# Router picks from raw logits of x1, ranks scanned per partition, and a gather list that is released alone

## The diff under test

The router weights are centred once, by a product with the matrix (1/C - identity); the logits are products of x1 itself, whose transposes alternate with the last output products. The picks are made on logits that are not divided by the deviation, before the exponentials; the two ranks are scans over each partition's one-hots, and TensorE counts only the eight totals per partition. The gates are computed after the slots. The list of gather rows is formed from PSUM directly and has a semaphore of its own; the one-hots of the tiles' experts and the scatter list come behind it. ScalarE squares after its copies. GpSimd's multiplication of the rows stays as it is.

```diff
+            v.memset(centre_c[:, :], 0.0).then_inc(s_rwk, 1)
+            dve.wait_ge(s_rwk, 1)
+            for b in range(B):
+                half = slice(b * C, (b + 1) * C)
+                v.tensor_scalar(centre_c[half, half], ident[half, half], -1.0 / C, None, ALU.add).then_inc(s_rwk, 1)
...
+            dve.wait_ge(s_rwc, 1)
+            v.tensor_copy(rw_c[:, :], ps[:, 4, 0:2 * E]).then_inc(s_rwk, 1)
             dve.wait_ge(s_std, 1)
             link(v.reciprocal(per_row(3), per_row(3)))
...
             variance(LN_GROUPS - 1, LN_GROUPS)
+            dve.wait_ge(s_lg, 8)
+            def first_of(onehot):
+                link(v.reduce_max(best, cand, axis=AX_X))
+                link(v.tensor_tensor(onehot, experts, each(best), ALU.is_equal))
+            link(v.reduce_max(best, logits, axis=AX_X))
+            link(v.tensor_tensor(shifted, logits, each(best), ALU.subtract))
+            link(v.scalar_tensor_tensor(cand, shifted, 0.0, experts, ALU.is_equal, ALU.mult))
+            first_of(pick1)
+            link(v.scalar_tensor_tensor(rest, pick1, NEVER, shifted, ALU.mult, ALU.add))
+            link(v.reduce_max(best, rest, axis=AX_X))
+            link(v.tensor_tensor(cand, rest, each(best), ALU.is_equal))
+            link(v.tensor_tensor(cand, cand, experts, ALU.mult))
             dve.wait_ge(s_std, 2)
             v.reciprocal(deviation[:, :], per_row(3)).then_inc(s_dev, 1)
-            dve.wait_ge(s_dev, 1)
-            dve.wait_ge(s_lg, 8)
-            link(v.tensor_tensor(probs, ps[:, 3, :].rearrange("p (h e) -> p h e", e=E), each(deviation[:, :]), ALU.mult))
-            link(v.reduce_max(first_, probs, axis=AX_X))
-            v.tensor_tensor(probs, probs, each(first_), ALU.subtract).then_inc(s_mx, 1)
-            dve.wait_ge(s_ex, 1)
-            link(v.reduce_sum(total, probs, axis=AX_X))
-            link(v.reciprocal(total, total))
-            link(v.tensor_tensor(probs, probs, each(total), ALU.mult))
...
-            dve.wait_ge(s_cnt, 2)
+            first_of(pick2)
+            link(v.tensor_tensor(both_bf, pick1, pick2, ALU.add))
             dve.wait_ge(m_tz, 1)
             for e in range(E):
-                ins = v.tensor_tensor_scan(incl[:, :, e], ps[:, 3, :].rearrange("p (h e) -> p h e", e=E)[:, :, e],
-                                           zeros[:, 0:H], 0.0, ALU.add, ALU.add)
+                ins = v.tensor_tensor_scan(incl[:, :, e], both_bf[:, :, e], zeros[:, 0:H], 0.0, ALU.add, ALU.add)
             link(ins)
-            link(v.tensor_tensor(offs, incl, ps[:, 3, :].rearrange("p (h e) -> p h e", e=E), ALU.subtract))
-            link(v.tensor_tensor(offs, offs, ps[:, 2, :].rearrange("p (h e) -> p h e", e=E), ALU.add))
+            v.tensor_copy(tot_bf[:, :], incl[:, H - 1, :]).then_inc(s_tot, 1)
+            dve.wait_ge(s_dev, 1)
+            v.tensor_tensor(rest, shifted, each(deviation[:, :]), ALU.mult).then_inc(s_mx, 1)
...
+            dve.wait_ge(s_cnt, 2)
...
-            link(v.tensor_scalar(start, start, float(TILE), None, ALU.mult))
-            link(v.tensor_tensor(offs, offs, start.unsqueeze(1).to_broadcast([P, H, E]), ALU.add))
+            link(v.scalar_tensor_tensor(base, start, float(TILE), ps[:, 2, 0:E], ALU.mult, ALU.add))
+            link(v.scalar_tensor_tensor(offs, incl, -1.0, base.unsqueeze(1).to_broadcast([P, H, E]), ALU.add, ALU.add))
...
+            dve.wait_ge(s_ex, 1)
+            v.reduce_sum(total, rest, axis=AX_X)
+            link(v.tensor_tensor(offs, both_bf, rest, ALU.mult))
+            link(v.reduce_sum(picked, offs, axis=AX_X))
+            link(v.scalar_tensor_tensor(total, total, EPS_GATE, picked, ALU.mult, ALU.add))
+            link(v.reciprocal(total, total))
+            v.tensor_tensor(rows[:, :, 2 * C:ROW], offs, each(total), ALU.mult).then_inc(s_rows, 1)
...
             dve.wait_ge(s_inv, HK // HK_BATCH)
-            link(v.tensor_copy(sorted_f, ps[:, 4, 0:NHI]))
...
+            v.tensor_scalar(p_of, sorted_i, FLOAT_MANTISSA - LOG_P, P - 1, ALU.logical_shift_right, ALU.bitwise_and)
+            link(v.tensor_scalar(h_of, sorted_i, FLOAT_MANTISSA, 255, ALU.logical_shift_right, ALU.bitwise_and))
+            link(v.scalar_tensor_tensor(token, p_of, float(H), h_of, ALU.mult, ALU.add))
+            v.tensor_scalar(gather_idx[:, :, :].rearrange("p t q -> p (t q)"), token, float(-H_BIAS), 0.0,
+                            ALU.add, ALU.max).then_inc(s_gi, 1)
...
             v.tensor_tensor(scatter_idx[:, :, :].rearrange("p t q -> p (t q)"), token, trash, ALU.add).then_inc(s_idx, 1)
+            note(v.tensor_tensor(tile_onehot[:, :, :], tile_f.unsqueeze(2).to_broadcast([P, NT, E]), ...))
...
# TensorE
+            pe.wait_ge(s_rwk, 3)
+            t_.matmul(ps[:, 4, 0:2 * E], centre_c[:, :], rw_d[:, :], start=True, stop=True).then_inc(s_rwc, 1)
...
-                if t % 2 == 0:
-                    pe.wait_ge(s_cen, LN_GROUPS + t // 2 + 1)
+                pe.wait_ge(s_x1, t + 1)
                 for i in range(4):
                     h = 8 * t + 2 * i
                     ins = t_.transpose(ps[:, t % 2, i * P:(i + 1) * P],
-                                       ln2[:, h:h + 2, :].rearrange("p h c -> p (h c)"), ident[:, :])
+                                       x1[:, h:h + 2, :].rearrange("p h c -> p (h c)"), ident[:, :])
...
+            for g in range(5):
+                o_products(g)
+            for t in range(8):
+                x1_transposes(t)
+                if t + 5 < 8:
+                    o_products(t + 5)
+                if t >= 1:
+                    router_logits(t - 1)
...
-            t_.matmul(ps[:, 2, :], before[:, :], picks, start=True, stop=True).then_inc(s_cnt, 1)
-            t_.matmul(ps[:, 3, :], ones[:, :], picks, start=True, stop=True).then_inc(s_cnt, 1)
+            pe.wait_ge(s_tot, 1)
+            t_.matmul(ps[:, 2, 0:E], before[:, :], tot_bf[:, :], start=True, stop=True).then_inc(s_cnt, 1)
+            t_.matmul(ps[:, 2, E:2 * E], ones[:, :], tot_bf[:, :], start=True, stop=True).then_inc(s_cnt, 1)
# ScalarE
             for g in range(LN_GROUPS):
-                squares(g, LN_GROUPS)
                 for t in (2 * g, 2 * g + 1):
...
+                squares(g, LN_GROUPS)
...
-            a.activation(route_mem[:, 0:8, :], route_mem[:, 0:8, :], ACT.Exp).then_inc(s_ex, 1)
-            w2_copies(3)
+            a.activation(route_mem[:, 32:40, :], route_mem[:, 32:40, :], ACT.Exp).then_inc(s_ex, 1)
             for gr in range(LN_GROUPS):
                 act.wait_ge(s_rx, gr + 1)
                 a.copy(group(rows, gr)[:, :, C:2 * C], group(rows, gr)[:, :, 0:C]).then_inc(s_ry, 1)
+            w2_copies(3)
# GpSimd
-            pool.wait_ge(s_idx, 1)
+            pool.wait_ge(s_gi, 1)
             for t in range(UNROLL):
                 gather(t)
...
+                if t == 0:
+                    pool.wait_ge(s_idx, 1)
```

More of the change, by code:

```diff
@@ L57 @@
 EPS_CONV, EPS_FFN, EPS_GATE = 1e-6, 1e-5, 1e-9
+NEVER = -3e38
 assert LAST >= 2 and UNROLL == 2 * RING and HK % HK_BATCH == 0 and 2 * TILE == BANK and TAIL <= TP and NCH == 2 * PAIRS and CH == NCH - 1
@@ L159, in metaformer_kernel @@
         rw_d = sb("rw_d", [P, 2 * E])
+        centre_c = sb("centre_c", [P, P])
+        rw_c = sb("rw_c", [P, 2 * E])
         bias = sb("bias", [P, 3])
@@ L176, in metaformer_kernel @@
         rank_e = sb("rank_e", [P, E])
+        tot_bf = sb("tot_bf", [P, E], BF16)
         exp_n = sb("exp_n", [P, 4, E])
@@ L227, in metaformer_kernel @@
         s_ex = sem("exponentials")
-        s_m = sem("picks_ready")
+        s_tot = sem("partition_totals")
         s_cnt = sem("ranks_counted")
+        s_gi = sem("gather_indices_ready")
+        s_rwc = sem("router_weights_centred")
+        s_rwk = sem("router_weights_kept")
         s_rows = sem("gates_ready")
@@ L656, in _ @@
             variance(LN_GROUPS - 1, LN_GROUPS)
-            dve.wait_ge(s_std, 2)
-            v.reciprocal(deviation[:, :], per_row(3)).then_inc(s_dev, 1)
-            dve.wait_ge(s_dev, 1)
             def temp(i):
@@ L666, in each @@
                 return ap.unsqueeze(2).to_broadcast([P, H, E])
-            probs, cand, pick1, pick2, rest, both_bf, offs, incl = (temp(i) for i in range(8))
+            shifted, cand, pick1, pick2, rest, both_bf, offs, incl = (temp(i) for i in range(8))
             both_bf = both_bf.rearrange("p h e -> p (h e)").bitcast(BF16)[:, 0:H * E].rearrange("p (h e) -> p h e", e=E)
             experts = rank_e[:, :].unsqueeze(1).to_broadcast([P, H, E])
-            first_, p1, p2, total = (stat[:, i, :] for i in range(4))
+            logits = ps[:, 3, :].rearrange("p (h e) -> p h e", e=E)
@@ L672, in _ @@
+            best, total, picked = (stat[:, i, :] for i in range(3))
             dve.wait_ge(s_lg, 8)
-            link(v.tensor_tensor(probs, ps[:, 3, :].rearrange("p (h e) -> p h e", e=E), each(deviation[:, :]), ALU.mult))
-            link(v.reduce_max(first_, probs, axis=AX_X))
```

(64 more changed lines are left out.)

## The program it belongs to

```python
x = x + L0_conv_ref(_ln_c(x), ...)         # g * einsum('bijk,bikl->bijl', a, b) @ Wo + bo
t = _to_tokens(x)                          # 8192 tokens of 64 channels
t = t + L0_ffn_ref(_ln_t(t), router_w, w1, w2, w3)

# inside L0_ffn_ref
logits = flat @ router_w.T                 # flat = normalised tokens, 8 experts
probs = softmax(logits)
topk_probs, topk_idx = top_k(probs, 2)
topk_probs = topk_probs / (sum(topk_probs) + 1e-09)
gates = einsum('nk,nke->ne', topk_probs, one_hot(topk_idx, 8))
h = silu(flat @ w1[e].T) * (flat @ w3[e].T)     # 682 hidden units per expert
out = einsum('ne,nec->nc', gates, h @ w2[e].T)
```

## Baseline

| | before |
|---|---|
| median of 3 runs | 563.19 us (562.68 to 563.55) |
| profiled execution, its own time | 563.96 us |
| span of its trace | 561.9 us |
| busy: PE, DVE, ACT, POOL | 79%, 63%, 37%, 55% |
| scatters, L448, x142 | 140.1 us busy, 987 ns each, 43.3 us idle before them, 39.9 of it issue |
| products with w1 and w3, L1074, x1420 | 174.6 us busy, 390 ns each |

### Its profile

The page is one execution under the profiler, slowest core; times in us unless marked ns, Lnnn a source line. Parts: engine busy times, 40 slices in busy tenths (PEclk is TensorE's granted clock), DMA queues, the critical chain, the costliest instruction groups (busy, mean ns, idle before and its releaser), DMA issues.

```text
span 561.9 us, 11333 instructions
## 1 busy us (share of the span) xinstructions
PE 442.3 (79%) x3769; PEld 333.6 (59%) x3770; DVE 355.7 (63%) x808; ACT 209.8 (37%) x427; POOL 308.2 (55%) x321
## 2 busy tenths in 40 slices
PE   0659998820454999999999999989889988989514
PEld 0527885810343777777777776666666666656313
DVE  3851157589992766766666676656666666666325
ACT  0653312460000444444444444444444344344201
POOL 7000002270006777777777777777777777777710
PEclk9969989555685999999999999999999999999855
DMA  8440010306005545544444544444444444457267
GB/s 186 99 112 1 2 53 0 151 25 278 40 1 177 167 171 169 169 167 165 167 167 162 167 168 163 165 158 135 160 168 142 148 165 152 139 163 215 84 227 229
DMA packets 47369, 78.34 MB, mean 139 GB/s; under 512 B 21040, under 2 KB 30256, under 8 KB 46960
## 3 DMA queue, kind: packets, MB, share of 16 engines
q1 hardware_dynamic: 38000, 63.33, 32.1%
q0 software_dynamic: 9344, 14.69, 10.9%
HBM read 22.81 MB, written 13.30 MB: 64 GB/s over the span
## 4 chain that ended last, share of the span: by engine, by line
PE 44%; POOL 24%; DVE 14%; issue 9%; DMA 5%; ACT 1%; SPq 0%; POOLq 0%; DVEq 0%; ACTq 0%
PE ps L1074 16%; POOL y_rows_of_picks L448 12%; POOL loop_mem L442 11%; PE ps L1087 9%; PE ps L1053 3%; PE ps L969 3%; PE ps L992 3%; DMA loop_mem<-token_rows,gather_idx 2%; PE ps L1059 2%; PE ps L957 2%; PE ps L1077 1%; PE ps L1009 1%; PE ps L958 1%; DMA arena<-x_dram 1%; DMA g_mat<-y_rows_of_picks 1%
## 5 line engine op out<-in xcount | busy, mean ns | idle before, releaser
L442 POOL DMA_INDIRECT loop_mem<-token_rows,gather_idx x142 | 139.6, 983 | 90.9 <-DVE scatter_idx L795 47.9
L1074 PE MATMUL ps<-x_tile,w_ring 64*128 64x256 f32 x1420 | 174.6, 390 | 0.0
L448 POOL DMA_INDIRECT y_rows_of_picks<-loop_mem,scatter_idx x142 | 140.1, 987 | 43.3 <-issue 39.9
L817 DVE TENSOR_TENSOR a_mat<-loop_mem,ps 128x512 f32<-128x512 f32 x142 | 97.7, 688 | 97.6 <-ACT loop_mem L537 94.0
L1074 PEld LDWEIGHTS ps<-x_tile,w_ring 64*128 64x128 f32 x1420 | 132.9, 189 | 40.0 <-issue 27.0
L537 ACT ACTIVATE loop_mem<-ps 128x512 f32<-128x512 f32 x142 | 84.8, 597 | 122.2 <-PE ps L1074 122.2
L1087 PE MATMUL ps<-a_mat,w_ring 128*64 128x256 f32 x852 | 107.6, 388 | 0.0
L1087 PEld LDWEIGHTS ps<-a_mat,w_ring 128*64 128x64 f32 x852 | 54.8, 136 | 32.4 <-issue 10.5
L547 ACT COPY y_both<-ps 128x256 f32<-128x256 f32 x71 | 26.4, 372 | 119.3 <-PE ps L1087 119.3
L423 POOL TENSOR_TENSOR g_mat<-a_mat,stat 128x1024 f32<-128x1024 f32 x4 | 7.6, 1901 | 86.2 <-DVE stat L653 86.2
L1053 PE MATMUL ps<-ident,loop_mem 128*128 128x128 f32 x142 | 30.8, 299 | 29.2 <-DMA loop_mem<-token_rows,gather_idx 29.2
(11 more groups left out here) (165 smaller groups left out, 471.1 us busy)
## 6 DMA issues: line engine op xcount, KB each, us to landing
w_ring<-w_all SPq DMA_DIRECT2D x71, 384.0 KB
w_ring<-w_all SPq DMA_DIRECT2D x71, 192.0 KB
token_rows<-arena SPq DMA_DIRECT2D x1, 4352.0 KB, 11.7
loop_mem<-L_ffn_w_dram SPq DMA_DIRECT2D x16, 160.0 KB
loop_mem<-token_rows,gather_idx POOLq DMA_INDIRECT x142
y_rows_of_picks<-loop_mem,scatter_idx POOLq DMA_INDIRECT x142, 2.3
arena<-x_dram SPq DMA_DIRECT2D x4, 512.0 KB, 8.1
x_rows<-a_mat SPq DMA_DIRECT2D x1, 2048.0 KB, 6.8
```

The lines of the kernel that those rows point to most:

```text
L442: g.indirect_dma_start(x_rows[j][:, q, :], None, rows_dram, bass.IndirectOffsetOnAxis(ap=gather_idx[:, t, q:q + 1], axis=0)).then_inc(m_x[ ...
L448: g.indirect_dma_start(y_dram, bass.IndirectOffsetOnAxis(ap=scatter_idx[:, t, q:q + 1], axis=0), y_rows[j][:, q * C:(q + 1) * C], None).th ...
L817: v.tensor_tensor(h, silu_buf[p], ps[:, 2 * p + 1, :], ALU.mult).then_inc(m_hd, 1)
L1074: ins = t_.matmul(ps[:, bank, c % 2 * TILE:(c % 2 + 1) * TILE], w13_ring[j % RING][k, c * P:(c + 1) * P], x_tile[j % RING][k, :], start=Tr ...
```

## On the chip

Run time went down by 1.3%.

The changed kernel takes 555.91 us (median of 4 runs, 555.66 to 556.17) against 563.37 us for the kernel before, measured again beside it: 7.46 us less, a ratio of 0.9866 with a 95% interval of 0.9849 to 0.9883. The forecast was 551.7 us with a range of 548.5 to 555.0; the kernel is faster, as forecast, but by two thirds of the 11.5 us, and its time lies 0.9 us above the range. The gain is clear of the scatter and is 1.3%; with 2% as the least that counts, the two kernels are the same, to which the forecast gave 0.02. The span of the profiled execution is 553.9 us against 561.9.

What follows compares the result with a forecast made beforehand. GpSimd's gathers and scatters set the end, which follows the first gather, with VectorE's chain ahead of it; gains 5.3 + 3.5 + 2.7 = 11.5 us give 551.7 us, range 548.5 to 555.0.

Steps and rivals of the forecast that it cites:

- The shorter routing chain: VectorE's routing passes before the sort: 28.2 us falls to 22.3 us, or 24.7 with the overlap allowance, a gain of 3.5.
- the term of 2.4 us for the overlap: Routing on VectorE: 2.4 us kept for passes slowed beside GpSimd's row multiply, which still runs next to the new chain.
- The strongest way to a slower kernel: Row multiply holds VectorE nearly 8.38 us; slower TensorE clock delays first scatters 6 us; 565 us; slower overall given 0.03.
- Picks start 5.3 us earlier: Before routing: transposing x1 itself removes GpSimd from the path, so the variance sum bounds the start, about 108.0; gain 5.3 us.
- 2.7 us behind the sort: Sort to first gather: expert one-hot, scatter lists, PSUM copy and steps behind the gather list leave the path; gain 2.7 us.
- The end moves one for one with the first gather: Expert loop: it is unchanged and GpSimd sets the end, so total time moves one for one with the first gather.
- The row store starts 1 us earlier and has over 20 us of slack: Row store: starts about 1 us earlier than before, with over 20 us of slack.
- The early weight product costs 0.3 us: VectorE's early path: the new weight product and copy add 0.3 us before the picks can start.

## Looking back

### Why the prediction was wrong

**Main cause.** The kernel became 7.46 us faster because its first gather comes 7.97 us earlier: 4.83 us by logits that are ready sooner, 2.71 us by a shorter way from the sort to the first gather, and 0.75 us ahead of the first output product, where executions differ anyway; the routing chain and the sort gave nothing (0.32 us lost). The gain was not the 11.5 us of the forecast because VectorE stood still beside GpSimd's row multiply for 6.5 us, and the prediction had put 2.4 us for it. The shorter routing chain itself is real: with the multiply left out, the time from the first routing pass to the first one-hot of the sort is 22.0 us in the changed kernel, against 22.3 us forecast (the terms named for it add up to 22.0, with 0.6 for the reciprocal). With the multiply it is 28.33 us, where 24.7 were forecast, and 28.16 in the kernel before. Leaving the multiply out of the changed kernel gave 550.64 us and moved the first gather 6.27 us forward, counted from the first output product; in the kernel before it gave 560.85 us and 2.39 us.

**The step that failed** is the term of 2.4 us for the overlap: the prediction said that the multiply "still runs beside" the new chain and kept what two passes had lost before. It measured 6.5 us. The 2.4 us were the loss of one particular overlap, not a property of the multiply. A VectorE pass with two inputs in SBUF waits for the GpSimd operation that began before it, each about 1.9 us long; passes with one such input do not. Before, reductions, reciprocals, a pass over PSUM and a wait for ScalarE stood beside the multiply, one two-input pass got through in 0.69 us (the GpSimd operation that met it took 2.36), and two waited: 1.47 and 0.86 us. After, the reciprocal that releases the multiply comes one reduction ahead of the second one-hot, the sum of the picks and eight scans, ten passes with two SBUF inputs; the waits are 1.33, 1.58 and 3.59 us. The change had also moved the scans from a PSUM operand to an SBUF one: with their operand in PSUM again they took 1.56 us beside the running multiply instead of 5.16, and the first gather came 2.8 us earlier. With the multiply started seven passes earlier the slow passes moved with it, and the reductions among them kept their 0.69 us.

The Trainium skill says it in "SBUF — State Buffer", section "Who interferes with whom": a VectorE instruction with two SBUF inputs contends with a GpSimd instruction that reads SBUF, the port pair that they share being "an exclusive lock", and one with at most one SBUF input (outside the two-port modes) does not. The traces agree: 5.16 against 1.56 us for the scans. By it the count of two-input passes within the multiply's 8.4 us could have been made from the diff. A bound of the waits was in the trace of before, as an estimate: its GpSimd operations of this size take 1.90 us each where nothing is beside them, so 7.6 us for four.

**The strongest way to a slower kernel: its first half is what came.** The prediction named the multiply, begun in the middle of the picks, holding VectorE for nearly its whole 8.38 us; VectorE waited for 6.5 us, where the multiply took 8.37. This stood there as a rival only, and the sum and the range were made without it. Its second half, a slower TensorE clock at the start of the loop that delays the first scatters by 6 us, did not come: the time from the first gather to the end is 391.0 us before and after.

**Picks start 5.3 us earlier: right in size, the reason only in part.** They start 5.58 us earlier; counted from the first output product it was 4.83 us where the sum had 5.6, and putting the logits back on the centred rows, in the old order, cost 4.8 us. But the prediction named the wait for GpSimd alone. In the kernel before, as in the one with the old order put back, TensorE stands idle for 1.59 us for it, and from then on its granted clock is 0.50, for over 11.5 us, so that the transposes and small products of the last spans ran at little more than half their rate (eight products in 1.73 instead of 0.96 us). By an estimate from the traces, of the 5.3 us for which VectorE stands still in the old order about 4.1 are this clock and about 1.2 the wait. In the changed kernel the clock was 1.00 until the logits were done. The clock falls in the new order too, but later: 15.4 to 19.6 us behind the first output product in five traces, against 12.0 to 12.9 in three with the old order. The wait did not bring it down by its length, as in one trace the clock fell when the wait had hardly begun, and in another TensorE was busy throughout; what does is open. So that the size came out was in part luck. (In the sum itself the variance sum's end and the 0.3 us give 108.2 and not 108.0.)

**2.7 us behind the sort: right.** 2.71 us by the two traces; with the gathers waiting for the scatter list and the one-hot back ahead of them, 2.3 us of it were lost again (559.84 us).

**The end moves one for one with the first gather: right.** The first gather came 7.97 us earlier in the profiled execution and its span was 8.0 us shorter. In eight kernels, the time from the first gather to the end was 390.7 to 391.4 us.

**The row store starts 1 us earlier and has over 20 us of slack: wrong, without effect.** The gates are finished at 134.3 instead of 131.5 us, later by 2.8. With 11.7 us for the store there are still about 16 us until the first gather.

**The early weight product costs 0.3 us: not settled.** (The matrix of this product is the identity minus 1/C, as the diff forms it, and not the reverse.) The new copy sits in VectorE's path at 32.33 us, but the profiled execution reached the first output product 0.75 us earlier than before, and others up to 0.6 us later than before; see the last section.

### What to carry to other kernels

Before a GpSimd pass over SBUF is left, or comes to lie, beside a VectorE chain, count the VectorE passes in its window by their SBUF inputs: those with two wait for the GpSimd operation that began before them, those with one, the other being absent or in PSUM, go through. This was seen beside a GpSimd operation that itself reads SBUF. When an edit moves the release of such a pass or moves an operand from PSUM to SBUF, the waits of the old trace are void; take the length of the GpSimd operations as the bound. And read the granted clock beside a wait of TensorE before the wait is made to pay for everything behind it: here the slower clock cost more than the wait.

### What the runs showed of the hardware

A batch of short instructions suffers in lumps. The eight scans, 0.26 us each when undisturbed, are not all slow: these two lines of the changed kernel's VectorE timeline are single scans of 1.87 and 1.94 us, each as long as a GpSimd operation. The next two, beside GpSimd's two short copies, took 0.42 and 0.44 us, and the last four 0.26 each.

```profile
119.72 1.87 DVE L704 TENSOR_TENSOR_SCAN xt<-xt,zeros 128x64 f32<-128x64 bf16 x1
...
121.52 1.94 DVE L704 TENSOR_TENSOR_SCAN xt<-xt,zeros 128x64 f32<-128x64 bf16 x1
```

GpSimd waits for VectorE too, but loses little: its operations of the same size in the centring take 1.90 us each, and the four of the multiply took 1.89 to 2.35 us, 8.37 in all. One such operation of the centring, in the kernel before:

```profile
95.14 1.90 POOL L423 TENSOR_TENSOR g_mat<-a_mat,stat 128x1024 f32<-128x1024 f32 x1 [0.87 <-DVE stat L653]
```

The two engines take turns, one VectorE pass of 0.69 us or less to one GpSimd operation of 1.9 us, as long as each of VectorE's passes has two inputs in SBUF, and so VectorE loses most of the time of the overlap.

The six kernels with the changed kernel's instructions in the first 88 us reached the first output product between 87.30 and 88.62 us, and the two with the old first stretch at 86.95 and 88.05. In all eight it goes with the clock between 31 and 44 us, where TensorE takes up steady work again after 8 to 11 us with little or none: the mean granted clock there was 0.75 in the two executions that came early, at 87.30 and 86.95, and 0.65 to 0.69 in the six others. Here are the changed kernel, the kernel before and the one with the early multiply:

```profile
31.00:44.00 13.00, 10.18 (x38) 5.16 (x38) 5.84 (x9) 7.57 (x12) 0.00 (x0) 0.75 0.29 66
```

```profile
31.00:44.00 13.00, 9.67 (x22) 4.21 (x22) 6.41 (x8) 7.83 (x12) 0.00 (x0) 0.69 0.29 65
```

```profile
31.00:44.00 13.00, 10.19 (x18) 4.54 (x18) 5.83 (x9) 6.69 (x11) 0.00 (x0) 0.65 0.29 66
```

What makes the clock rise sooner or later there was not tried. An offset of this size, 1.2 to 1.3 us, lies between the changed kernel's profiled execution and those of its five variants. The medians of three variants stand 1.0 to 1.5 us above what was expected, while the stages inside the traces agree within 0.3 us where one term alone was tested. The offset is the likely reason, but only one execution of each kernel has a trace, so this is not shown.
